# A 17-tap convolution on TensorE by overlapping 32-point real Fourier transforms, with the inverse on VectorE

### Which function is being tuned?

```python
h = jnp.maximum(_layernorm(x, axis=-1), 0.0)              # input of layer 1; xc is its transpose
h1 = relu(_bn(_conv1d(xc, conv1_w, 0), bn1...))           # 256 -> 256 channels, one tap
h2 = _bn(_conv1d(h1, conv2_w, 8), bn2...)                 # 256 -> 256 channels, 17 taps, padding 8
x_conv = jnp.transpose(relu(h2 + xc), (0, 2, 1))
s = x @ w_se.T + b_se                                     # 3 numbers per position
A = jnp.exp(-dist(s)) * mask                              # 1024 x 1024, mask = adj
msg = relu(x @ w_msg.T + b_msg)
x_nmp = jnp.einsum('bnm,bmd->bnd', A, msg)
gi = concatenate([x_conv, x_nmp], -1) @ w_ih.T + b_ih     # then a GRU cell
gh = x @ w_hh.T + b_hh
r, z = sigmoid(gi_r + gh_r), sigmoid(gi_z + gh_z)
out = (1 - z) * tanh(gi_n + r * gh_n) + z * x             # added to the layer's input
```

### Which lines change?

The convolution is computed block by block: 65 windows of 32 positions, each 16 further than the last. conv1 is now made with positions on the partitions, so that the transform of a window is a matmul with a table of cosines and sines (`windows`). Per frequency the 256 x 256 transformed taps are multiplied with the spectrum, real and imaginary parts by separate matmuls of 65 columns (`product`). VectorE takes the results from PSUM and does the inverse transform as a factored sequence of 75 additions and scaled additions over 130 columns (two output chunks by 65 windows) or two and four times that. The taps are transformed once, at the start: transposed by TensorE, stored to DRAM, loaded again with 7 output channels' taps on the partitions, and multiplied with a table in f32. The order around it changes as well: conv1 and the messages of the next sequence run between the two halves of the gates, the gates start with the operands that are ready first, `hidden` splits straight from PSUM, and the normalisation moves from VectorE to ScalarE.

```diff
+TAPS, POINTS, STEP, WINDOWS, REAL, SINES = 17, 32, 16, 65, 32, 15
+COMP = 2 * WINDOWS
+UNITS = [(1, 15), (9, 7), (5, 11), (13, 3), (2, 14), (10, 6), (4, 12)]
...
-                        for a, col in enumerate(taps):
-                            for i, (w, v) in enumerate(((w_hi, seq_hi), (w_hi, seq_lo), (w_lo, seq_hi))):
-                                ins = nc.tensor.matmul(ps[:, bank, at:at + width], w[:, col:col + P], v[:, k, s, a:a + width],
-                                                       start=(k == 0 and a == 0 and i == 0),
-                                                       stop=(k == C - 1 and a == len(taps) - 1 and i == 2))
...
+            def windows(b, j):
...
+                passes = ((h1_hi, 0), (h1_lo, 0), (h1_hi, 1))
+                for c in range(C):
+                    cut = slice(c * P, (c + 1) * P)
+                    if j < T:
+                        for n, (v, s) in enumerate(passes):
+                            ins = nc.tensor.matmul(bank[:, c * own:(c + 1) * own], v[:, j, cut], fmat[:, s, 0:own],
+                                                   start=(n == 0), stop=(j == 0 and n == 2))
+                    if j > 0:
...
+                            ins = nc.tensor.matmul(over, v[:, j - 1, cut], fmat[:, s, own:FCOLS],
+                                                   start=(j == T and n == 0), stop=(n == 2))
...
+                def product(bank, at, terms):
+                    for m in range(C):
+                        dst = ps[:, bank, at + m * WINDOWS:at + (m + 1) * WINDOWS]
+                        n, count = 0, 3 * C * len(terms)
+                        for f, x_hi, x_lo, block, size in terms:
+                            for c in range(C):
+                                w, v = c * REAL + f, c * size + block
+                                for wt, data in ((wf_hi, x_hi), (wf_lo, x_hi), (wf_hi, x_lo)):
+                                    ins = nc.tensor.matmul(dst, wt[:, w, m * P:(m + 1) * P], data[:, v, 0:WINDOWS],
+                                                           start=(n == 0), stop=(n == count - 1))
...
+                def real(k):
+                    return [(cosine(k), X_hi, X_lo, cosine(k), REAL), (sine(k), X_hi, X_lo, sine(k), REAL)]
+                def imaginary(k):
+                    return [(sine(k), X_hi, X_lo, cosine(k), REAL), (cosine(k), XN_hi, XN_lo, k - 1, SINES)]
...
+                    if n < SPECIAL:
+                        k = UNITS[n][1 - one]
+                        product(BANK_MIX[n % 2][one], 0, real(k))
...
+                        product(BANK_MIX[n % 2][one], COMP, imaginary(k)).then_inc(pe_mix, 1)
+                    else:
+                        product(BANK_MIX[n % 2][0], 0, [(1, X_hi, X_lo, 1, REAL)]).then_inc(pe_mix, 1)
+                        product(BANK_MIX[n % 2][1], 0, [(0, X_hi, X_lo, 0, REAL)])
+                        product(BANK_MIX[n % 2][1], COMP, real(8))
+                        product(BANK_MIX[n % 2][1], 2 * COMP, imaginary(8)).then_inc(pe_mix, 1)
...
+                distances(0)
+                distances(1)
+                for s in range(2 * SPECIAL + 1):
+                    mixing(s)
+                    if s + 2 < PIECES:
+                        distances(s + 2)
+                    if 2 <= s < 2 + T:
+                        passing(s - 2)
...
+                gate(BANK_HN, 2 * D, from_h, True, True)
...
+                gate(BANK_R, 0, from_h, True, False)
...
+                pe.wait_ge(n_done, 4 * (b + 1))
+                gate(BANK_R, 0, from_n, False, False)
...
+                pe.wait_ge(xc_done, 4 * (b + 1))
+                gate(BANK_R, 0, from_c, False, True)
...
+                if not last:
+                    conv1(b + 1, 1 - p)
+                    messages(b + 1, 1 - p)
...
+                    dve.wait_ge(pe_mix, 2 * (SPECIAL + 1) * b + 2 * n + 2)
+                    dve.wait_ge(act_cp, (SPECIAL + 1) * b + n + 1)
...
+                    step(f"s{n}", add(two(buf, *sums), held, copy))
+                    step(f"d{n}", sub(two(buf, *diffs), held, copy))
...
+                weigh(14)
+                unit(6)
+                turned(5)
+                weigh(15)
+                turned(6)
+                turned(7)
+                ends()
+                even_points()
+                nmp_low(0)
...
+                results()
+                scaled(0)
+                shifted(0, 0)
+                shifted(0, 1)
+                nmp_low(1)
+                scaled(1)
+                conv_low(0, 0)
```

More of the change, by code:

```diff
@@ L43, with cosine, sine @@
 PAIRS = [(0, 0), (0, 1), (1, 0), (1, 1), (0, 2), (2, 0)]
+TAPS = 17
+POINTS = 32
+STEP = 16
+WINDOWS = 65
+ROW = 66
+REAL = 32
+SINES = 15
+IN_CHUNK = P // STEP
+PER_UNIT = 7
+CO_UNITS = 37
+RAW_ROWS = PER_UNIT * TAPS
+GCOLS = REAL * PER_UNIT
+FCOLS = REAL * IN_CHUNK + REAL
+COMP = 2 * WINDOWS
+def cosine(k):
+    return 1 + k
+def sine(k):
+    return 1 + SINES + k
+UNITS = [(1, 15), (9, 7), (5, 11), (13, 3), (2, 14), (10, 6), (4, 12)]
+SPECIAL = len(UNITS)
 def wait(engine, sem, value):
@@ L72, in build @@
     OFF_HH = OFF_IH + 2 * C * 3 * D
[L73 to L85, removed]
+    OFF_END = OFF_HH + C * 3 * D
+    WCHUNK = 1026
+    CUTS = [0] + list(range(C * D, OFF_END, WCHUNK)) + [OFF_END]
+    PLAIN = len(CUTS) - 1
+    PIECE = 4
+    PIECES_WF = -(-CO_UNITS // PIECE)
+    RAW_RING, TURN_RING, UNIT_RING, RING = 4, 3, 3, 2
+    assert weights.shape[1] == OFF_END + C * D * TAPS and H == 2 and C == 2 and T == 8 and PLAIN == 6
     with ExitStack() as ctx:
@@ L214, in turn @@
[L214 to L221, removed]
@@ new lines, in build @@
+            place_t = spare_2[0:TAPS, 256:256 + 13 * TAPS]
+            waves_p = spare_2[0:POINTS, 512:512 + REAL]
+            ones = spare_2[:, 544:544 + P]
+            BANK_NT = (0, 1, 2, 3, 5)
+            BANK_AGG1 = (6, 0, 1)
+            BANK_W1 = (2, 3, 5, 0, 1)
+            BANK_W2 = (5, 0)
+            BANK_S2 = (1, 5)
+            BANK_AGG2 = (2, 3)
+            BANK_WF = (4, 7)
+            BANK_TURN = (6, 5)
+            STEP_UNITS = [(range(5 * s, 5 * s + 2), range(5 * s + 2, 5 * s + 3), range(5 * s + 3, 5 * s + 5)) for s in range(NG + 2)]
@@ L247, in _ @@
+                    for i in range(TAPS - RAW_RING, TAPS):
+                        store_tap(i)
                     for g in range(NG):
                         sp.dma_start(W1[:, g], l0_w1[g].rearrange("(c p) h -> p c h", p=P)).then_inc(l0_w1_in, 16)
[L249 to L270, removed]
@@ L271, in _ @@
+                    sp.wait_ge(pe_turn, TAPS)
+                    feed(0)
+                    feed(1)
+                    sp.wait_ge(pe_agg1, NG * C)
+                    sp.dma_start(NT[SLOT - 1:SLOT].rearrange("p g q n -> p (g q n)"), ones_row).then_inc(bias_row_in, 16)
+                    for i in range(2, PLAIN):
+                        feed(i)
+                    for i in range(PIECES_WF):
+                        feed_units(i)
                     load_rest(sp, 0)
@@ new lines, in products @@
+                    def products(units):
+                        for n in units:
+                            rows_of = TAPS * channels(n)
+                            piece = n // PIECE
+                            if n == 0:
+                                pe.wait_ge(tables, 2)
+                            if n == 1:
+                                pe.wait_ge(fmat_low, 1)
+                            arrived = 16 * (piece // UNIT_RING + 1)
+                            pe.wait_ge(unit_in[piece % UNIT_RING], arrived)
+                            wait(pe, wf_low, n - 1)
+                            for c in range(C):
+                                last = nc.tensor.matmul(ps[:, BANK_WF[n % 2], c * GCOLS:(c + 1) * GCOLS],
+                                                        tap_units[0:rows_of, piece % UNIT_RING, n % PIECE, c * P:(c + 1) * P],
+                                                        tapmat[0:rows_of, :], start=(c == 0), stop=True, skip_group_check=True)
+                            last.then_inc(pe_wf, 1)
@@ new lines, in _ @@
+                    pe.wait_ge(placed, 6)
+                    pe.wait_ge(waves_in, 16)
+                    for co in range(PER_UNIT):
+                        lo = (PER_UNIT - 1 - co) * TAPS
+                        last = nc.tensor.matmul(ps[0:RAW_ROWS, BANK_WF[0], co:GCOLS:PER_UNIT], place_t[:, lo:lo + RAW_ROWS],
+                                                waves_p[0:TAPS], start=(co == 0), stop=True, skip_group_check=True)
+                    last.then_inc(pe_tables, 1)
+                    for i in range(TAPS):
+                        turned(i)
@@ new lines, in body, with nmp @@
+                for s in range(2 * SPECIAL + 1):
+                    high(s)
+                    if s % 2 == 0:
+                        copied(s // 2)
+                    if s + 2 < PIECES:
+                        exponential(s + 2)
+                    if not last and 9 <= s < 13:
```

(193 more changed lines are left out.)

1226 lines of the change are left out of this document (686 added, 540 removed).

### What does the profiler show before the change?

The page is one execution under the profiler, slowest core; times in us unless marked ns, Lnnn a source line. Parts: engine busy times, 40 slices in busy tenths (PEclk is TensorE's granted clock), DMA queues, the critical chain, the costliest instruction groups (busy, mean ns, idle before and its releaser), DMA issues.

```text
span 2395.5 us, 41551 instructions
## 1 busy us (share of the span) xinstructions
PE 2304.4 (96%) x15188; PEld 1505.2 (63%) x15188; DVE 1422.3 (59%) x3077; ACT 874.8 (37%) x1538; POOL 537.1 (22%) x481
## 2 busy tenths in 40 slices
PE   6599999999999999999999999999999999999998
PEld 5475665747566485765747566574756647576673
DVE  6874664638467374745637465563846637474653
ACT  4342433324243332433334243332424333243431
POOL 1031221303122131311303122130312213131220
PEclk9799999999999999999999999999999999999998
DMA  5220211202121030211202021120211103021110
GB/s 194 88 61 27 67 58 45 71 11 88 36 63 62 11 98 18 85 40 46 71 18 93 23 73 53 44 72 18 85 33 63 62 11 98 18 85 40 38 51 27
DMA packets 68824, 134.53 MB, mean 56 GB/s; under 512 B 8438, under 2 KB 12150, under 8 KB 68598
## 3 DMA queue, kind: packets, MB, share of 16 engines
q1 hardware_dynamic: 65958, 128.96, 16.9%
q10 hardware_dynamic: 2640, 2.62, 0.3%
HBM read 114.32 MB, written 17.24 MB: 55 GB/s over the span
## 4 chain that ended last, share of the span: by engine, by line
issue 66%; POOL 18%; PE 11%; DVE 3%; ACT 1%; DMA 1%; POOLq 0%; SPq 0%; DVEq 0%; ACTq 0%
POOL a_lo L821 11%; PE ps L1413 4%; PE ps L1268 4%; POOL m_lo L817 3%; POOL a_hi L828 3%; PE ps L1361 2%; POOL rstd L811 1%; PE ps L508 0%; DVE w_lo L374 0%; PE ps L522 0%; PE ps L1346 0%; POOLq L820 0%; DMA w_raw<-in_weights 0%; DVE w_raw L388 0%; PE ps L557 0%
## 5 line engine op out<-in xcount | busy, mean ns | idle before, releaser
L1413 PE MATMUL ps<-seq_hi,w_hi 128*128 128x256 f16 (+1 forms) x2560 | 699.2, 273 | 0.2
L1413 PE MATMUL ps<-seq_hi,w_lo 128*128 128x256 f16 (+1 forms) x2560 | 698.3, 273 | 0.0
L1413 PE MATMUL ps<-seq_lo,w_hi 128*128 128x256 f16 (+1 forms) x2560 | 698.1, 273 | 0.0
L821 POOL TENSOR_TENSOR a_lo<-E,a_hi 128x512 f16<-128x512 f32 x256 | 310.4, 1215 | 697.6 <-ACT a_hi L886 697.4
L879 ACT ACTIVATE E<-ps,nsq 128x512 f32<-128x512 f32 x256 | 176.1, 688 | 484.3 <-PE ps L1346 348.6
L1094 DVE SCALAR_TENSOR_TENSOR E<-E,adj 128x512 f32<-128x512 f32 x256 | 203.6, 805 | 226.2 <-ACT E L879 226.0
L1413 PEld LDWEIGHTS ps<-seq_lo,w_hi 128*128 128x128 f16 x2560 | 250.2, 98 | 71.6
L828 POOL TENSOR_TENSOR a_hi<-h_hi,a_lo 128x512 f32<-128x512 f16 x64 | 85.7, 1339 | 930.9 <-ACT a_lo L947 930.9
L1413 PEld LDWEIGHTS ps<-seq_hi,w_hi 128*128 128x128 f16 x2560 | 249.4, 97 | 47.3 <-issue 2.1
L1413 PEld LDWEIGHTS ps<-seq_hi,w_lo 128*128 128x128 f16 x2560 | 249.1, 97 | 32.3
L1233 DVE SCALAR_TENSOR_TENSOR a_lo<-ps,a_lo 128x512 f32<-128x512 f32 x64 | 44.3, 692 | 372.5 <-PE ps L1268 369.2
(11 more groups left out here) (189 smaller groups left out, 3729.4 us busy)
## 6 DMA issues: line engine op xcount, KB each, us to landing
adj<-in_adj_t SPq DMA_DIRECT2D x256, 256.0 KB, 2.7
xrow<-in_x SPq DMA_DIRECT2D x16, 512.0 KB
tr<-in_x SPq DMA_DIRECT2D x32, 256.0 KB, 2.7
out<-c2f SPq DMA_DIRECT2D x32, 256.0 KB, 2.1
out<-tr SPq DMA_DIRECT2D x32, 256.0 KB, 2.4
xrow<-in_x SPq DMA_DIRECT2D x16, 484.0 KB
c2f<-in_x SPq DMA_DIRECT2D x32, 242.0 KB
w_raw<-in_weights SPq DMA_DIRECT2D x8, 512.0 KB, 4.8
```

Source lines behind the costliest of these rows:

```text
L821: nc.gpsimd.tensor_tensor(a_lo[:, j % T], E[:, j % 2], a_hi[:, j % T], ALU.subtract).then_inc(pool_alo, 1)
L1413: ins = nc.tensor.matmul(ps[:, bank, at:at + width], w[:, col:col + P], v[:, k, s, a:a + width], start=(k == 0 and a == 0 and i == 0), sto ...
```

### What were the times without the change?

| | before |
|---|---|
| time, median of 3 runs | 2397.6 us (2395.92 to 2399.03) |
| span of the profiled execution | 2395.5 us |
| TensorE busy | 2304.4 us (96%), 15188 matmuls |
| VectorE busy | 1422.3 us (59%), 3077 instructions |
| ScalarE busy | 874.8 us (37%) |
| GpSimd busy | 537.1 us (22%) |
| from 337 to 474 us: TensorE busy, VectorE busy, granted clock | 136.00 of 137, 83.20, 1.00 |
| the same place in the chain of waits, two sequences apart | 336.99 and 622.21 us |
| convolution matmuls begin in the first sequence, after | about 133 us |

### What was expected?

TensorE, busy 96% of the span, was taken to bound the kernel. About 133 us per sequence, 9.5 less, saves 150 us over 16; the start gives back about 15 us: 2262 us, between 2130 and 2400 us.

### Did it help?

Slower: a run takes 5.2% more time than it did.

The kernel with the change takes 2520.6 us (median, 2519.13 to 2524.56) against 2397.6 us: 1.0517 times the time before, 95% interval 1.0502 to 1.0532, slower by 123 us. 2262 us was forecast.

A forecast was written before the change was run, and what follows sets the result against it.

The forecast's parts named there:

- The price of a product: Convolution products on TensorE: 65 columns with fresh weights at 40 ns, between 28 and 55; 30 us per sequence.
- The rival named there: TensorE's products: weight loads set 55 ns, products take 41 us, about 2480 us; slower overall had chance 0.18.
- I allow 4 to 7 us of new stalls: Sequence loop: stalls per sequence because some of VectorE's added work falls on the path; about 133 us per sequence.
- The price of VectorE's last part: Last unit to last low part: about 33 us of VectorE, against 33 us of TensorE work needing no convolution output.
- The start-up's term: Kernel start: transforming the taps, with its round trip through DRAM, gives back about 15 us.
- The two sums of work: Work per sequence: TensorE about 128 us; VectorE 100 to 106 us against about 83 before.

The follow-up runs named there:

- the three loop edits: Kernel with the change, plus piece of A written over its adjacency tile, four tiles written contiguously, next sequence's normalisation moved later: 2305.0 us, ratio 0.9624 to before.

### Why was the prediction wrong?

The forecast was 2262 us: 9.5 us less in each sequence, 15 us more at the start. Measured were 4.4 us more in each sequence and 57 us more at the start, 2520.6 us.

**The main cause.** The transform took TensorE's work down from 140.3 to 123.2 us a sequence, but waits for other engines in three places then set the sequence, and they cost more than the work saved: with the exponential freed of its wait for GpSimd, four tiles written contiguously and the next sequence's normalisation moved later, the kernel took 2305.0 us, 216 us less, with the same number of matmuls and of VectorE instructions. (The contiguous tiles leave out the reference's order of positions, so this time shows the cause and isn't that of a finished kernel.) The start-up's 57 us come on top.

**The price of a product was too high, and this was not where it failed.** The forecast put a matmul of 65 columns with fresh weights between 28 and 55 ns and took 40; the trace has 30. The rival named there, that weight loads set the pace at 55 ns, did not occur; that its 2480 us lie near the measured time is chance. The Trainium skill's "TensorE: Matmul & The Clock Gate", section "Back-to-back issue gap", has a formula for an isolated matmul, by which an estimate for 65 columns is 29.6 ns, and says that it counts too little for small sizes; the measured 30 ns agree with the formula and not with the warning. TensorE's work was forecast at 128 us and is 123.2.

**The step that failed: "I allow 4 to 7 us of new stalls".** TensorE now idles about 22 us a sequence. The 4 to 7 us came from sums of each engine's work by stage. No engine was full in the stage of the products; a loop through two of them set its end. A piece of A (a 128x512 tile of the message sums' weights) takes ScalarE's high part (0.62 us), GpSimd's low part (1.16 us) and ScalarE's exponential (0.69 us) one after the other, because two exponential tiles are shared, 2.54 us with the handovers and about 3.5 us where ScalarE also does the next sequence's normalisation, which the change had moved there. With a wait for a load (below) the low parts of the sixteen pieces start over 48 us, and TensorE's own work there is 36 us (744 products at 30 ns, 14 distances, 8 message sums of 1.29 us). Before, ScalarE waited in the same loop (135.7 us in all), and that cost nothing beside a TensorE that was busy 136.00 of 137 us. With the exponential's wait for GpSimd alone taken away the kernel took 2417.6 us, 103 us less, and the 47.3 us that TensorE had waited for the exponential were gone. What the normalisation inside the loop costs alone was not tried.

**A wait that was not seen.** The load of the next sequence's input is issued behind the stores of the last one, and the sums of its normalisation stood in VectorE's program before the third piece. Before the change the load had long landed when VectorE came to it (0.9 us of waits in all); now VectorE waited 112.9 us in 15 sequences, with the pieces and TensorE's products behind it. With the normalisation moved five pieces later the kernel took 2442.3 us, 78 us less.

**The price of VectorE's last part was too low.** From the last unit of the inverse to the last low part VectorE works without a gap, and TensorE's gates wait for it. The forecast counted every 512 columns at 0.69 us. Eight operations there write f16 at every fourth position and take 1.29 to 1.35 us. Written contiguously they take 0.68 us, and the kernel took 2457.0 us, 64 us less (ScalarE's writes into the same tiles became shorter with them, so the two engines' shares are open). The inverse on half of the columns speaks for this part too: it took 2426.8 us, 94 us less, but it made VectorE faster in the stage of the products as well.

**The start-up's term was four times too small.** 15 us were forecast, 56.6 measured. At least 42 are the transform of the taps: without it, filled with a constant by ScalarE, layer 0 was stored 42 us earlier and the kernel took 2473.2 us. 17 of them are the turning and the trip through DRAM (2503.5 us without that), the other 25 the 148 f32 matmuls between those of layer 0 with the splitting of their results. ScalarE's fill itself held layer 0 up by 5.6 us, so the transform's share can be up to 48 us. The 9 to 14 us left lie in layer 0 as it is now arranged. 6.5 of them go with the granted clock, as its first 80 matmuls take 17.2 us at 0.50 where they took 10.7 at 0.87, but no run shows that apart, and the rest is open.

**What was right.** The two sums of work were nearly right: TensorE 123.2 us where 128 were forecast, VectorE 97.7 (293.10 / 3) where 100 to 106 were. The window transforms do wait for VectorE's low parts, as forecast (53.8 us in all). With the three loop edits a sequence takes 132.4 us, where 133 were forecast for the change itself, but that is luck in part: 119.1 us of TensorE's work and 13 us of idle time stand where 128 and 5 were forecast. The order of the work was what the forecast had wrong.

### What carries over to other kernels?

When a change takes work from the busiest engine, follow one item (a tile, a piece) around its loop through all engines that share its buffers, and add up that round trip; it is hidden as long as the busiest engine's own step is longer, and sets the pace where that step becomes shorter. Look also for waits in an in-order engine's program that were free only because the stage before them was long, such as a load that had time to land. A transform that is done once still pays its chain in full at the start: here 42 us or more.

### What did the runs show of the hardware that was not expected?

- **A fill on GpSimd held VectorE.** While GpSimd filled two tiles of 16384 f16 (13.8 and 13.9 us), four tensor_scalar operations of VectorE stood for 28.4 us; two of them count about 13.9 us each, against 0.41 in a run without the fill. The Trainium skill's "SBUF — State Buffer", section "SBUF: two separate sides", says that the port pair which the two engines share is locked for a whole instruction. The trace agrees.
- **With f16 written at every fourth position VectorE's pace halved**, 1.32 us against 0.68 for 512 columns from PSUM (its f16 operand is read at the same step, so the write isn't apart), and ScalarE's as well, which only writes at that step, 1.40 against 0.60. The Trainium skill's "SBUF — State Buffer", section "Door 1: The DMA port swizzle", says that bf16, also 16 bits wide, can be strided by 8 elements for free. These rows differ from it, and the measurement decides.
- **TensorE's clock fell inside a sequence.** Windows of the kernel after, columns as above, in VectorE's last part:

```profile
545.00:550.00 5.00, 2.79 (x14) 1.09 (x12) 5.00 (x7) 3.77 (x4) 0.00 (x0) 1.00 0.00 0
550.00:555.00 5.00, 2.62 (x12) 0.98 (x10) 5.00 (x15) 0.13 (x1) 0.00 (x0) 0.98 0.00 0
555.00:560.00 5.00, 3.97 (x10) 1.50 (x11) 4.96 (x12) 0.00 (x0) 0.00 (x0) 0.50 0.01 3
```

After two stretches of 5 us in which TensorE was busy for 2.79 and 2.62 us, the granted clock is 0.50, the lower of its two levels, and ten matmuls take 3.97 us. VectorE is busy throughout, so TensorE would have waited there anyhow. In the run with the exponential freed, 48 products that followed a wait of 5.0 us took 2.63 us at a granted clock of 0.50, where 48 of the next steps take 1.44 us. What the low clock costs the kernel was not tried.
